# Loading 64 words of each sorted row in the message pass instead of all 165

### What is the reference?

```python
row, col = (edge_index[0], edge_index[1])       # src, dst
msg = jnp.concatenate([x[col], edge_attr], axis=1)
msg = jnp.maximum(msg @ W1a + b1a, 0.0) @ W1b + b1b
summed = jax.ops.segment_sum(msg, row, num_segments=x.shape[0])
counts = jax.ops.segment_sum(jnp.ones((row.shape[0],), msg.dtype), row, num_segments=x.shape[0])
agg = summed / jnp.maximum(counts, 1.0)[:, None]
h = jnp.concatenate([x, agg], axis=1)
out = jnp.maximum(h @ W2a + b2a, 0.0) @ W2b + b2b
```

### What does the change do?

The message pass's window buffer holds 64 words for each row in place of 165, and each load takes words 101 to 164 of a row alone. VectorE reads the whole buffer where it read a slice. In HBM the rows stay 660 bytes apart, so the two rows of a partition, 1,320 bytes in one run before, become two runs of 256 bytes with a gap between them. The source pass still loads whole rows.

```diff
@@ pass_messages
-        window = sb("window3", [128, NW, 2, ROW], I32)
+        window = sb("window3", [128, NW, 2, D], I32)
@@
-                    load_windows(sp, g, "msg", rnd, window, filled, freed, 0, ROW)
+                    load_windows(sp, g, "msg", rnd, window, filled, freed, EA_W + META, ROW)
@@
-                                                window[:, 2 * n:2 * n + 2, :, EA_W + META:ROW].bitcast(F32)
+                                                window[:, 2 * n:2 * n + 2, :, :].bitcast(F32)
                                                 .rearrange("p w j d -> p (w j) d"),
                                                 ALU.add).then_inc(pre_done, 1)
```

### What does the profiler show before the change?

One profiled execution on the slowest core, in us unless ns is written; L12 is line 12 of the kernel. 1 busy time (PEld: TensorE's weight loads), 2 busy tenths in 40 slices (PEclk: granted clock), 3 DMA queues, 4 the chain that ended last, 5 costly groups with the idle time before them and its releaser, 6 DMA issues. The chain is left out here.

```text
span 3490.1 us, 60857 instructions
## 1 busy us (share of the span) xinstructions
PE 2321.8 (67%) x18284; PEld 1966.9 (56%) x18284; DVE 1645.8 (47%) x3153; ACT 1151.6 (33%) x2987; POOL 1147.9 (33%) x1107
## 2 busy tenths in 40 slices
PE   0032333223323333199999999999699799999998
PEld 0022222222222222088888888887688688888886
DVE  6922222222222222354445444443888666666663
ACT  0000000000001000155665566565355244444443
POOL 0088887888888888500000000000211000000000
PEclk9555555555555555599999999999799699999998
DMA  1022222222222222344434444442000066665562
GB/s 52 0 77 79 65 78 79 72 73 78 73 70 78 78 66 81 82 118 114 115 112 120 113 116 116 114 115 62 0 0 0 1 180 176 174 172 168 166 174 60
DMA packets 272654, 319.95 MB, mean 92 GB/s; under 512 B 79211, under 2 KB 246123, under 8 KB 272623
## 3 DMA queue, kind: packets, MB, share of 16 engines
q1 hardware_dynamic: 206623, 250.55, 24.9%
q0 software_dynamic: 66000, 69.02, 7.7%
HBM read 249.49 MB, written 69.03 MB: 91 GB/s over the span
## 5 line engine op out<-in xcount | busy, mean ns | idle before, releaser
L554 POOL DMA_INDIRECT sorted_rows<-rowbuf,posbuf x825 | 1030.1, 1249 | 423.3 <-issue 423.3
L529 PE MATMUL ps_q<-w1a_bot_twice,ea_t 128*125 128x128 f32 x900 | 232.7, 436 | 810.1 <-ACT ea_t L299 730.8
L529 PEld LDWEIGHTS ps_q<-w1a_bot_twice,ea_t 128*125 128x125 f32 x900 | 201.8, 323 | 858.6 <-ACT ea_t L299 761.8
L769 PE MATMUL ps_mat<-one_hots,weighted 128*125 128x125 bf16 x3900 | 512.3, 296 | 61.3 <-ACT weighted L804 55.1
L769 PEld LDWEIGHTS ps_mat<-one_hots,weighted 128*125 128x125 bf16 x3900 | 488.4, 214 | 61.6 <-DVE weighted L750 61.6
L804 ACT ACTIVATE weighted<-one_hots,low_weights 128x125 bf16<-128x125 bf16 x1300 | 476.0, 560 | 48.2 <-DVE one_hots L660 47.5
L430 DVE TENSOR_TENSOR rest<-ea,rowbuf 125x704 f32<-125x704 f32 x75 | 67.3, 898 | 839.0 <-ACT rowbuf L294 838.7
L294 ACT ACTIVATE rowbuf<-ea 125x704 bf16<-125x704 f32 x75 | 59.2, 790 | 1149.8 <-DMA sorted_rows<-rowbuf,posbuf 1118.5
L1052 PE MATMUL ps_msg_t<-by_src,msg 128*64 128x125 f32 x2600 | 349.6, 276 | 0.0
L836 POOL TENSOR_TENSOR agg_t<-agg_t,staged_t 64x125 f32 x25 | 11.2, 450 | 908.2 <-ACT staged_e L821 908.2
L788 PE MATMUL ps_agg_e<-window,one_hots 128*125 128x193 bf16 x1300 | 308.7, 319 | 0.0
(11 more groups left out here) (217 smaller groups left out, 3332.8 us busy)
## 6 DMA issues: line engine op xcount, KB each, us to landing
window<-sorted_rows SPq DMA_DIRECT2D x1300, 165.0 KB, 2.4
ea<-in_edge_attr_dram SPq DMA_DIRECT2D x75, 343.8 KB
sorted_rows<-rowbuf,posbuf POOLq DMA_INDIRECT x825, 3.5
x<-in_x_dram SPq DMA_DIRECT2D x1, 781.2 KB
out_dram<-x SPq DMA_DIRECT2D x3, 250.0 KB
src_i<-in_src_dram SPq DMA_DIRECT2D x1, 402.8 KB
dst_i<-in_dst_dram SPq DMA_DIRECT2D x1, 402.8 KB
ew<-in_edge_weight_dram SPq DMA_DIRECT2D x1, 402.8 KB
```

The source lines that it names most:

```text
L529: last = nc.tensor.matmul(ps_q[:, a, 0:w], ea_t[0:w, a, 0:EP], wa2[0:w, 0:w], start=True, stop=True)
L554: nc.gpsimd.indirect_dma_start(g["rows"], bass.IndirectOffsetOnAxis(ap=posbuf[j][:, t:t + 1], axis=0), rowbuf[j][:, t, :], None).then_inc( ...
L769: last = nc.tensor.matmul(ps_mat[ring(n)][:, w, :], weighted[:, n, a, :, s], hot[:, n, OF_SRC, :, s], start=(j == 0 and a == 0), stop=(j = ...
```

### What were the times without the change?

| | |
|---|---|
| median of 3 runs | 3487.59 us |
| span of the profiled execution | 3490.1 us |
| TensorE busy in the span | 2321.8 us (67%) |
| VectorE busy | 1645.8 us (47%) |
| ScalarE busy | 1151.6 us (33%) |
| bytes moved by the sync engine's queue (q1) | 250.55 MB in 206,623 packets |
| source pass, about 1400 to 2430 us: TensorE busy | 957.62 us |
| message pass, 2830 to 3490 us with the final dense part: TensorE busy | 649.67 us |

### Faster or slower?

Change in run time: +1.1%.

The changed kernel takes 3528.61 us (median of 4 runs, 3522.77 to 3544.4) against 3494.8 us for the kernel before (4 runs). The ratio is 1.0107, with a 95% interval of 1.0071 to 1.0144: about 1.1% slower. 3,486 us had been forecast, with a range of 3,474 to 3,498.

What follows compares the result with a forecast made beforehand. The prediction took TensorE to bound the last pass, with the removed bytes running beside it and only the starting fill on the path: 3,487.6 - 1.5 is about 3,486 us, with 3,474 to 3,498 holding it 8 times in 10.

Steps and rivals of the forecast that it cites:

- TensorE sets the pace: Last pass, about 650 us: TensorE busy for all 610.00 us from 2830 to 3440, VectorE for 413.61 us.
- what it said of the bytes: Last pass's loads: 67 MB of 110 MB removed, all running beside TensorE, so off the path except the fill at the start.
- a 256 B packet takes 19.2 ns of a DMA engine: Window loads: packet price taken from the final store, giving an estimated 8.0 us for a source tile beside TensorE's 26.4 us.
- the queue's share halves to about 30%: Load queue in the last pass: share expected to fall from 60% to about 30%.
- some 3.6 us to spare in a tile: Sync engine in the last pass: slack for each tile, from 86.8 us in all waited for freed windows.
- doubling the packets should not use that up: Sync engine's window loads: 256 packets in place of 128 should still fit its some 3.6 us to spare for each tile.
- The term of the issue: Sync engine's price for a load: store issues' median 0.315 us with about 1,000 packets in most, against 0.333 us for a window.
- The way to the other side: Sync engine, last pass: issue grows with packets or short unaligned reads cost more; kernel ends near 3,615 us; slower chance 0.10.
- its own sum: Sync engine's time for a tile if each issue costs 0.333 us more: 22.8 + 8.7 = 31.5 us against 26.4.
- 1 to 2 us come back at the start of the pass: Fill at the last pass's start, where a load holds VectorE for 4.03 us: 1 to 2 us taken back.

### Why was the prediction wrong?

The forecast was 3,486 us, no change, and the kernel came out at 3528.61 us, 1.07% slower (0.7% to 1.4%).

**The main cause.** The sync engine needs 0.543 us to issue a load of the new pattern, where it needed 0.333 us for the old one. With 26 loads in each of 25 source tiles that is 26 x 0.210 = 5.5 us more of its time for a tile. It had been waiting 3.9 us in each tile for freed windows (85.1 us in 560 us, which are 21.7 tiles of 25.82 us), so its own work was 21.9 us a tile. It is now 21.9 + 5.5 = 27.4 us, more than the 25.82 us that TensorE needs. The tile was measured at 27.3 us. The message pass changed from bound by TensorE to bound by issue, and 24 tiles of it took 655.0 us in place of 617.0 us.

**What shows that it is issue and not transfer.** With the table of window starts read from SBUF, which frees some 4.2 us of the sync engine's time in a tile and leaves the loads as they are, packets of 256 B and issues of 0.543 us included, the kernel took 3488.18 us, ratio 0.9995. With the change's load on half of the partitions alone (the other half's words left out of the sums), at half the packets and a DMA share of 16%, a tile still took 27.3 us and the kernel 3544.0 us in one run. With two runs of 656 B for each partition, at nearly the old bytes, it took 3535.64 us. With four runs of 256 B, twice the change's packets and twice its queue share (63.5%), but words that the sums don't want, TensorE was never idle and a tile took 25.83 us.

**What makes the issue dear.** It is not the number of runs (0.373 us with four). A kernel whose second run starts 164 words behind the first, and not 165 (so that it adds wrong words), brought the issue from 0.543 to 0.373 us and the kernel to 3487.59 us. The distances between runs, 165 words throughout in the one and 164 and 166 in turn in the other, are all that differs between the two loads. Nor is it the length of a run or the bytes: evenly spaced runs of 164 words cost 0.543 us too. With half as many evenly spaced runs, on 64 partitions, it was 0.537 us.

So it is shown that two evenly spaced runs for each partition are dear to issue here, and that one word less between them makes the issue cheap. What stays open is why: no run shows what makes even spacing dear. Nor is it all that goes with a dear issue. Seven loads at the kernel's start, which every version has, fill 64 partitions with one row each. They took 0.471 to 0.597 us each to issue in the kernel before, the three first lines here among them. The last line is one of 128 partitions:

```profile
L249 SPq DMA_DIRECT2D w1a_bot_twice<-in_L_gnn_W1a_dram x1: 579/579/579, 32.4 to 32.4; - x1
L259 SPq DMA_DIRECT2D gW<-in_L_gnn_W_dram x1: 596/596/596, 33.6 to 33.6; - x1
L259 SPq DMA_DIRECT2D W1a_top<-in_L_gnn_W1a_dram x1: 472/472/472, 35.4 to 35.4; - x1
L259 SPq DMA_DIRECT2D W2a<-in_L_gnn_W2a_dram x1: 343/343/343, 37.0 to 37.0; - x1
```

One run for each partition alone therefore did not make an issue cheap. But each of these was issued once, and the eight other loads of lines 249 to 259 took from 0.337 to as much as 0.586 us (four of them, with 128 partitions, 0.343 to 0.586 us), so they do not show that 64 partitions are the reason. They do weaken the run on half of the partitions: some of its 0.537 us may belong to the 64 partitions.

**Step by step.**

- That TensorE sets the pace and VectorE never waits for a load: right for the kernel before, and what it said of the bytes held. In the run with 229 contiguous words for each partition, 31% of the bytes went away at an unchanged issue of 0.333 us, and the time stayed (ratio 0.9994).
- That a 256 B packet takes 19.2 ns of a DMA engine, so that the queue's share halves to about 30%: right. 19.6 ns and 31.7% were measured.
- That the sync engine has some 3.6 us to spare in a tile: right within a tenth. It was 3.9 us.
- That doubling the packets should not use that up, as the final store's four issues, most of about 1,000 packets, had a median of 0.315 us (one took 2.416 us): this step failed. The term of the issue was put at no more than before and measured +0.210 us. As a statement on the number of packets it nearly holds, since with four runs for each partition 512 packets were issued in 0.373 us. But the store's runs lie otherwise: the 8 of a partition are 125 rows of 64 words apart in HBM and the next partition starts 64 words on, where the change's lie 165 words apart throughout. A price was carried from one pattern to another because their packets were of one size.
- The way to the other side was named with this mechanism, an issue that grows, but at 0.333 us more for each load and a chance of 0.10 for a slower kernel. With the 0.210 us measured, its own sum gives 22.8 + 5.5 = 28.3 us for a tile, 1 us above what came, since 22.8 came from 26.4 - 3.6 with a tile time of 660 / 25, while that stretch also held the start and the dense part that ends the kernel. By the forecast's own 3.6 us the margin was 3.6 / 26 = 0.14 us an issue. So small a margin called for a much larger chance.
- That 1 to 2 us come back at the start of the pass, since the first loads bring fewer bytes: wrong, though too small to matter. The first load held VectorE for 4.06 us, where it had been 4.03 us.

The sync engine's issues alone took 26 x 0.543 = 14.1 us of a 27.3 us tile, and beside the reads of its starts and the register work they set the pace. For a single load of the change the issue is short beside the transfer: 0.543 us to issue, 2.2 us to land. It is the sum over a tile that went wrong. Short packets were poor for their bytes: 256 B in 19.6 ns (after) against 1,320 B in 0.602 x 560 x 16 / 81,938 = 65.8 ns (before), both with the queue's small packets counted in. It did not matter, as the queue was 32% busy.

### What carries over to other kernels?

When a kernel issues a load every microsecond (here 26 in 25.8 us), treat the issuing engine as an engine of its own: add its issues, its register reads and its waits for a period, and ask how much slack is left before changing the pattern of a load. Look, too, at where the runs of the new pattern lie, and measure its price instead of taking it from another pattern with packets of the same size. On 128 partitions, window loads were cheap to issue with one run for each (0.333 us) and with two or four that are not evenly spaced (0.373 us). Two evenly spaced ones were not (0.543 us), and the price hardly changed with a fifth of the bytes (0.537 us on 64 partitions against 0.543 us with 164 words a run). And cutting bytes from a queue that no one waits for won nothing: the best that any of these loads did was the time of before.

### What did the runs show of the hardware?

- A window load of 128 partitions was issued from the sync engine in 0.333 us with one run for each partition (330 or 229 words), in 0.373 us with two or four runs that are not evenly spaced, and in 0.543 us with two runs 165 words apart throughout (64 or 164 words each). On 64 partitions the last kind took 0.537 us. Seven loads of 64 partitions with one row each took 0.471 to 0.597 us, each issued once. Within a kind nearly every issue took the same time (from 2860 to 3420 us 542 to 561 ns after, 332 to 333 ns before), and 512 packets cost no more than 256 (0.373 us both, not evenly spaced).
- A packet of 256 B took 19.6 ns of one of the 16 DMA engines (after), and one of 1,320 B 65.8 ns (before), the queue's small packets counted in.
- The same dense work behind the pass took 42.0 us at a granted clock of 0.72 (before) and 54.5 us at 0.54 (with four runs for each partition).
- The sync engine's read of 13 register values took 0.97 us from SBUF. From HBM it took 1.84 us in the changed kernel, and 1.25 us more ahead of it for the table's address.
